# Wo's product moved into the next step of a gated attention layer, on eight Trainium2 cores

## The chip, the cores and the metric

The kernel runs on the 8 cores of one Trainium2 chip. Every core does the same work on two of the 16 sequences, with no exchange between cores. The metric is the device time of the slowest core, in microseconds (us); each measurement is the median of several runs.

## What is computed

One layer on x of 16 x 2048 x 1024: gated slot attention with four heads, then a feed-forward block, each with its residual and layer norm. Cut to what matters:

```
q, k = silu(x @ Wq), silu(x @ Wk); v = x @ Wv          # 4 heads of 256
f = log_sigmoid(x @ Wf) / 8;  s = 1 - exp(f)           # 4 heads of 64 slots
hk = hk * exp(f) + k s;  p = softmax(q hk / 16)        # recurrence over time
hv = hv * exp(f) + s v;  o = p hv
o = o * rsqrt(mean(o * o) + 1e-5) * g_norm_w
x1 = layernorm(x + o @ Wo)
hidden = x1 @ W1 + b1
act = relu(hidden + d1 * sin(theta + 0.1 * hidden))    # d1 from the phase weights
y = layernorm(x1 + act @ W2 + b2)
```

## The kernel before

A core's 4096 rows of x are 32 units of 128 rows (NU). Ahead of the loop, the weights Wq, Wk, Wv and Wf are loaded with a cast by POOL's queue, and the Q/K projections of the units 0 to 3 are done. Then one loop over steps n runs on all engines, each with its own order written out by hand, held together by semaphores. Within step n TensorE (PE) does, in this order:

- the scores K^T Q of unit n (L534, into bank 4), and between the others three or four "groups" of the Q/K projection of later units (`qk`, L470: 32 matmuls of 128 columns each). `groups(n)` deals 112 groups out evenly over 31 steps.
- the transposes of the slot weights (L543), the output of unit n-1 (L556 and L561, into banks 2 and 3), the K state update (L573, bank 7), the logits (L585 and L589, bank 6)
- the two halves of V of unit n+1 (`v_half`, L479) with the V state product (L603) between, then the gate of unit n+2 (`gate`, L485)
- eight transposes of the normalized output of unit n-1 (L617, one helper at L445) into bank 5, two of the softmax result (L623)
- Wo's first half (`wo_half`, L493, into bank 2), the cumulative sum of the gate (L489), the score weights W (L638, banks 4 and 6), and Wo's second half (bank 3).

Groups, V halves and gates share the banks 0 and 1 by turns. `NO` numbers them in the order of the program; number k goes to bank k%2, and `ge(t, s_pev, k - 1)` makes PE wait until the k-1 evictions of the numbers 0 to k-2 are done. ScalarE (ACT) makes them in the same order: SiLU for a group (L913), a copy for a V half (L919), an exponential for the gate (L924).

ACT's step: the SiLUs of the groups with the squares of the output (L963) between; the logarithm and exponential that make the root mean square (L983, L986); the eviction of V's first half (L919); the softmax exponential (L996); the layer norm of unit n-2, four operations L1003 to L1009; the eviction of V's second half (L919); the softplus (L924, L926) and the gate exponentials (L933 to L937). SiLU and exponential/logarithm live in different function tables, and a load stands ahead of the first of each kind.

VectorE (DVE) masks the scores (L730), makes -p (L687), copies the transposed slot weights (L736), finishes the layer norm statistics of unit n-2 (L740 to L745), updates the K state (L752, L756), sums the squares (L764, L769), prepares the softmax (L773 to L779), normalizes the output (L785), finishes the softmax (L791, L793), updates the V state (L804), copies the transposed output out of bank 5 (L809) and the transposed softmax (L813), adds Wo's first half to the residual (L817, L820), masks W (L825) and adds the second half (L830). POOL casts the states (L422, L427) and x1 (L434).

Transfers: POOL's queue loads x of unit n+7 with a cast to bf16 (`load_xb`, L379) into one of two buffers, and converts W1 and W2 to bf16 in DRAM in 32 pieces (`to_bf16`, L375): one a step from step 3, two a step from step 13 to 23. SP's queue transposes K of unit n+1 (L271), stores and reloads the decays (L319, L283, L284), reloads the residual x of unit n+1 (L328), transposes x of unit n+6 into one of six slots (`x_transpose`, L264), and stores x1 of unit n-2 (L339, L341). All queues take their instructions in order. In step 31 POOL loads W1 (L407) and SP transposes the first two chunks of x1 (L313); the feed-forward half starts with L655, when these are there and Wo's last half is added.

The wait of a projection group, the wait of Wo for the copy, and the end of the step:

```
k = NO["qk", m, j]
x_ready(m)
ge(t, s_pev, k - 1)
...
ge(t, s_ot, m + 1)
wo_half(m, 0, PS[2][:, 0:512])
...
wo_half(m, 1, PS[3][:, 0:512])
```

Of the kernel before, what the change touches and what calls it, by code (L numbers as in the profile page):

```python
# [30 lines left out]
def build_program():  # L31
# [31 lines left out]
    at = {"wq": 0, "wk": 8192, "wv": 16384, "qk2": 24576, "xfm": 32768, "wf": 38912, "qk0": 40960, "wo": 45056,  # L63
# [3 lines left out]
          "hvb": 75520, "x1b": 80384, "xt": 90624, "xb": 98816, "b2b": 100864, "cols": 101888, "b1c": 102080,  # L67
# [3 lines left out]
               "theta": 77056, "xb0": 61440, "wst": 82432})  # L71
    M = nc.alloc_sbuf_tensor("M", [128, 105016], BF16)
# [22 lines left out]
    xfm = lambda m, dc, n=128: vb("xfm", m % 6 * 1024 + dc * 128, n)  # L95
# [67 lines left out]
    for n in range(NU):  # L163
        for m, j in groups(n):
            NO["qk", m, j] = len(NO)
        for m in ((0, 1) if n == 0 else (n + 1,)):
            if m < NU:
                for hf in range(2):
                    NO["v", m, hf] = len(NO)
        if n + 2 < NU:  # L170
            NO["z", n + 2] = len(NO)
    ALLP = len(NO)

    def qk_done(m):

        return (NO["t", 15] if m < 4 else NO["qk", m, 3]) + 1

    def k_done(m):
        return (NO["t", 15] if m < 4 else NO["qk", m, 1]) + 1

    def v_done(m):
        return NO["v", m, 1] + 1

# [4 lines left out]
    with contextlib.ExitStack() as stack:  # L188
# [5 lines left out]
        s_xbp, s_xb = [sem("xb_first%d" % i) for i in range(4)], [sem("xb_load0"), sem("xb_load1")]  # L194
# [33 lines left out]
        s_oT, s_ot, s_a, s_x1p, s_bn, s_mv, s_nm = (sem("o_t"), sem("o_t_ev"), sem("a_mm"), sem("x1_pre"), sem("x1_bn"),  # L228
# [19 lines left out]
        def _(e):  # L248
# [9 lines left out]
            def x_transpose(m):  # L258

                if m >= 6:  # L260
                    ge(e, s_proj, v_done(m - 6))
                if m >= 8:
                    ge(e, s_xfm[m % 4], 16 * (m // 4 - 1))
                e.dma_start_transpose(out=vb("xfm", m % 6 * 1024, 1024).rearrange("p (dc t) -> p dc t", dc=8),  # L264
                                      in_=vb("xb", m % 2 * 1024, 1024)).then_inc(s_xfm[m % 4], 16)
# [40 lines left out]
            for n in range(NU + 3):  # L306
# [17 lines left out]
                m = n + 1  # L324
                if 4 <= m < NU:
                    e.wait_ge(s_st[m % 4], 16 * (m // 4))
                    ge(e, s_x1b, m - 3)
                    e.dma_start(out=XS(m % 4), in_=x_ap[m // UPS, m % UPS * 128:(m % UPS + 1) * 128, :]).then_inc(  # L328
                        s_xt[m % 4], 16)
                if n + 6 < NU:  # L330
                    e.wait_ge(s_xb[n % 2], 16 * (n // 2 + 2))
                    x_transpose(n + 6)
# [33 lines left out]
        def _(e):  # L366
# [11 lines left out]
            def load_xb(m):  # L378
                e.dma_start(out=vb("xb", m % 2 * 1024, 1024),  # L379
                            in_=x_ap[m // UPS, m % UPS * 128:(m % UPS + 1) * 128, :]).then_inc(s_xb[m % 2], 16)  # L380
# [12 lines left out]
            load_xb(5)  # L393
            e.dma_start(out=B2B, in_=b2_h.ap().rearrange("(a f) -> a f", a=1).broadcast_to([128, D])).then_inc(s_b2, 16)
            for n in range(NU + 3):
# [13 lines left out]
                for m in ((6, 7) if n == 0 else (n + 7,)):  # L409
                    if m < NU:  # L410
                        e.wait_ge(s_xfm[(m - 2) % 4], 16 * ((m - 2) // 4))
                        load_xb(m)

                for i in (range(n - 3, n - 2) if 3 <= n < 13 else range(2 * n - 16, 2 * n - 14) if 13 <= n < 24 else ()):
# [28 lines left out]
        def _(t):  # L443
# [81 lines left out]
            for n in range(NU + 3):  # L525
# [19 lines left out]
                if len(G) > 1:  # L545
                    qk(*G[1])
                m = n - 1
                if 0 <= m < NU:

                    ge(t, s_x1p, 2 * m)  # L550
# [13 lines left out]
                if len(G) > 2:  # L564
                    qk(*G[2])
# [11 lines left out]
                if len(G) > 3:  # L577
                    qk(*G[3])
                if u:
# [11 lines left out]
                    i_.then_inc(s_L, 1)  # L591
                if n == 0:
# [19 lines left out]
                m = n - 1  # L612
                if 0 <= m < NU:
                    ge(t, s_oe, 2 * m + 2)
                    ge(t, s_ot, m)
                    for i in range(8):
                        i_ = transpose(PB[5][:, i * 128:(i + 1) * 128], vb("obf", i * 128, 128), IDB, i == 0, i == 7)  # L617
                    i_.then_inc(s_oT, 1)
# [6 lines left out]
                if 0 <= m < NU:  # L625
                    ge(t, s_ot, m + 1)
                    ge(t, s_wocast, 4)
                    ge(t, s_wocp, 4)
                    wo_half(m, 0, PS[2][:, 0:512])
# [13 lines left out]
                if 0 <= m < NU:  # L643
                    wo_half(m, 1, PS[3][:, 0:512])
# [25 lines left out]
        def _(v):  # L670
# [39 lines left out]
            neg_p(0)  # L710
# [6 lines left out]
            v.scalar_tensor_tensor(trow(8), trow(6), 0.1, trow(2), ALU.mult, ALU.mult).then_inc(s_theta, 1)  # L717
            v.wait_ge(s_thT, 3)
# [4 lines left out]
            for n in range(NU + 3):  # L723
                u = n < NU
                m = n - 1
                prev = 0 <= m < NU
                if u:
# [10 lines left out]
                if 0 <= m2 < NU:  # L738
                    v.wait_ge(s_x1p, 2 * m2 + 2)
                    v.bn_stats(col(C_ST + 6, 6), XS(m2 % 4)[:, 512:1024]).then_inc(s_bn, 1)  # L740
                    v.wait_ge(s_bn, 2 * m2 + 2)
                    ge(v, s_x1, m2 - 1)
                    v.bn_aggr(col(C_MV + 2 * (m2 % 2), 2), col(C_ST, 12)).then_inc(s_mv, 1)
                    v.wait_ge(s_mv, m2 + 1)
                    v.tensor_scalar_mul(col(C_NM + m2 % 2), col(C_MV + 2 * (m2 % 2)), -1.0).then_inc(s_nm, 1)  # L745
# [14 lines left out]
                if prev:  # L760

                    v.wait_ge(s_zs, m + 1)
                    ge(v, s_u, m)
                    v.scalar_tensor_tensor(col(C_T, 4), col(C_ZS + 4 * (m % 2), 4), VD * EPS,  # L764
                                           col(C_ZS + 4 * (m % 2), 4), ALU.mult, ALU.mult).then_inc(s_t, 1)
                    v.wait_ge(s_t, m + 1)
                    v.wait_ge(s_sq, 4 * m + 4)
                    ge(v, s_lu, m)
                    v.tensor_tensor(col(C_U, 4), col(C_T, 4), col(C_SS, 4), ALU.add).then_inc(s_u, 1)  # L769
# [11 lines left out]
                if prev:  # L781
                    v.wait_ge(s_rs, m + 1)
                    ge(v, s_oT, m)
                    for g in range(2):
                        v.tensor_tensor(vb("obf", g * 512, 512).rearrange("p (h d) -> p h d", h=2),  # L785
# [298 lines left out]
```

## Time and profile before

| | us |
|---|---|
| median of 3 runs | 1638.67 |
| lowest and highest | 1636.13, 1650.01 |
| the profiled execution, its own time | 1650.63 |
| its span on core 6, the slowest | 1649.0 |
| its spans on the cores 0 to 7 | 1621.4, 1633.4, 1625.9, 1631.2, 1624.4, 1640.5, 1649.0, 1624.1 |
| PE busy, share of the span | 1520.8, 92% |
| VectorE, ScalarE, POOL busy | 764.9, 662.3, 161.1 |

The profile takes one execution and shows its slowest core. A span goes from the core's first instruction to its last; the time of the execution is a little longer. Matmuls overlap, so the duration of a group of them contains some 0.07 to 0.17 of the next; the distance between two starts is the time that one really costs PE.

### The profile page before, as it was taken

The numbers are of one execution on the slowest core, as the hardware profiler recorded it, in microseconds if no ns is written. First come the engines' busy times: TensorE is split into PE (matmuls) and PEld (weight loads), VectorE is DVE, ScalarE is ACT, GpSimd is POOL, SyncE is SP. The second block draws the span as 40 slices with busy tenths as digits, with TensorE's granted clock in tenths as the row PEclk, the third lists the DMA queues.
The fourth block names the chain that finished last, engine by engine and source line by source line (L and its number), as shares of the span: only waits on it lengthen the run. The fifth ranks groups of instructions, "written<-read, shape, count | busy, mean of one in ns | idle before, by whom it ended". The sixth has DMA issues, their size and how long they took to land.

```text
span 1649.0 us, 31886 instructions; the slowest of 8 cores (1621.4 to 1649.0 us)
## 1 busy us (share of the span) xinstructions
PE 1520.8 (92%) x10931; PEld 833.5 (51%) x10931; DVE 764.9 (46%) x1581; ACT 662.3 (40%) x1330; POOL 161.1 (10%) x213
## 2 busy tenths in 40 slices
PE   5789999998878899968999999999999999999997
PEld 2466666665656666623444444444444444444443
DVE  0155565555545555554416335244263352452542
ACT  1446565555545555533225124142152241331421
POOL 2032222221211211121000000000000000000000
PEclk9889999999989999979999999999999999999999
DMA  9786666799999944389320110211201102101101
GB/s 140 115 212 135 136 135 142 142 155 148 142 121 131 192 103 91 94 218 304 92 77 26 52 52 28 76 51 26 77 26 51 52 27 77 50 2 67 36 8 45
DMA packets 149357, 158.88 MB, mean 96 GB/s; under 512 B 108207, under 2 KB 117837, under 8 KB 148686
## 3 DMA queue, kind: packets, MB, share of 16 engines
q1 hardware_dynamic: 132894, 107.80, 28.2%
q0 software_dynamic: 16304, 49.03, 17.3%
q8 instruction: 91, 1.49, 0.4%
q14 instruction: 68, 0.56, 0.2%
HBM read 123.47 MB, written 58.75 MB: 111 GB/s over the span
## 4 chain that ended last, share of the span: by engine, by line
PE 72%; DMA 11%; SPq 4%; DVE 4%; issue 4%; ACT 3%; another core or an unknown queue 1%; POOL 1%; DVEq 0%; ACTq 0%; POOLq 0%
PE ps L665 27%; PE ps L655 26%; PE ps L470 8%; PE ps L493 5%; DMA dec<-M 5%; DMA M<-x 2%; DMA M<-x1b 2%; SPq L264 2%; PE ps L479 2%; ACT L983 1%; DVE M L809 1%; DMA M<-wo 1%; PE ps L534 1%; SPq L271 1%
## 5 line engine op out<-in xcount | busy, mean ns | idle before, releaser
L655 PE MATMUL ps<-M 128*128 128x512 bf16 x2048 | 446.1, 380 | 11.9 <-DMA M<-x1b 8.2
L665 PE MATMUL ps<-M 128*128 128x512 bf16 x2048 | 443.3, 379 | 0.0
L655 PEld LDWEIGHTS ps<-M 128*128 128x128 bf16 x2048 | 200.2, 98 | 256.6 <-issue 17.8
L665 PEld LDWEIGHTS ps<-M 128*128 128x128 bf16 x2048 | 200.4, 98 | 241.6
L879 DVE SCALAR_TENSOR_TENSOR M<-M,ps 128x512 bf16<-128x512 bf16 x256 | 190.6, 747 | 259.3 <-ACT M L1038 252.8
L1038 ACT ACTIVATE M<-ps,M 128x512 bf16<-128x512 f32 x256 | 174.3, 687 | 220.4 <-DVE M L879 177.3
L470 PE MATMUL ps<-M 128*128 128x128 bf16 x3584 | 226.8, 223 | 19.3 <-issue 16.3
L470 PEld LDWEIGHTS ps<-M 128*128 128x128 bf16 x3584 | 211.8, 100 | 26.5 <-issue 26.5
L493 PE MATMUL ps<-M 128*128 128x512 bf16 x512 | 124.8, 388 | 33.5 <-DVE M L809 33.5
L845 DVE TENSOR_TENSOR M<-ps,M 128x512 f32<-128x512 f32 x64 | 41.2, 686 | 242.0 <-PE ps L665 241.2
L479 PE MATMUL ps<-M 128*128 128x512 bf16 x512 | 122.4, 383 | 0.0
L493 PEld LDWEIGHTS ps<-M 128*128 128x128 bf16 x512 | 46.1, 99 | 89.9 <-issue 43.2
L913 ACT ACT_TABLE_LOAD x31 | 39.8, 1283 | 121.5 <-PE ps L470 121.5
L871 DVE TENSOR_SCALAR M<-M 128x512 bf16<-128x512 bf16 x256 | 88.3, 347 | 0.0
L913 ACT ACTIVATE M<-ps 128x512 bf16<-128x512 f32 x112 | 66.6, 597 | 49.8 <-PE ps L470 46.9
L1025 ACT ACTIVATE M<-M 128x1 f32<-128x1 f32 x32 | 6.5, 203 | 186.4 <-DVE M L862 186.3
L1025 ACT ACT_TABLE_LOAD x15 | 19.2, 1283 | 133.5 <-DVE M L862 133.4
L479 PEld LDWEIGHTS ps<-M 128*128 128x128 bf16 x512 | 45.8, 98 | 52.9 <-issue 7.6
L427 POOL TENSOR_SCALAR M<-M 128x256 bf16<-128x256 f32 x60 | 55.5, 931 | 146.7 <-DVE M L804 141.6
L445 PE MATMUL ps<-M 128*128 128x128 bf16 x419 | 38.0, 231 | 31.1 <-DMA M<-x 13.1
L752 DVE TENSOR_TENSOR M<-ps,M 128x512 f32<-128x512 f32 x28 | 19.4, 691 | 92.5 <-PE ps L573 92.5
L963 ACT ACTIVATE M<-ps 128x256 bf16<-128x256 f32 x128 | 49.0, 383 | 30.4 <-PE ps L561 23.9
(110 smaller groups left out, 1276.6 us busy)
## 6 DMA issues: line engine op xcount, KB each, us to landing
M<-x SPq DMA_DIRECT2D x32, 512.0 KB, 9.5
x1tm<-M SPq DMA_DIRECT2D x32, 512.0 KB, 3.6
M<-x1tm SPq DMA_DIRECT2D x32, 512.0 KB, 3.3
y<-M SPq DMA_DIRECT2D x32, 512.0 KB, 2.6
M<-x POOLq DMA_DIRECT2D x32, 256.0 KB, 6.5
x1b<-M SPq DMA_DIRECT2D x32, 256.0 KB, 2.8
w1b<-w POOLq DMA_DIRECT2D x16, 512.0 KB, 9.0
w2b<-w POOLq DMA_DIRECT2D x16, 512.0 KB, 16.4
```

The source lines that it names most:

```text
L427: e.tensor_scalar(hvb(n + 1, p * 256, 256), vf("hva", p * 256, 256), ec_u(n, p), None, ALU.mult).then_inc(s_hvb, 1)
L470: i_ = t.matmul(PS[k % 2][:, i * 128:(i + 1) * 128], vb(W, dc * 1024 + (j % 2 * 4 + i) * 128, 128), xfm(m, dc), start=i == 0 and dc == 0, ...
L479: i_ = t.matmul(PS[k % 2][:, 0:512], xfm(m, dc), vb("wv", dc * 1024 + hf * 512, 512), start=dc == 0, stop=dc == 7)
L493: i_ = t.matmul(bank, ot_u(m, i * 128, 128), WOv(i * 1024 + hf * 512, 512), start=i == 0, stop=i == 7)
L655: i_ = t.matmul(HB[g % 4], W1v(dc * 4096 + fc * 128, 128), XF(c % 2, dc * CF, CF), start=dc == 0, stop=dc == 7)
L665: i_ = t.matmul(YB[n % 2][dh], ACTB(fc * CF + tt * 128, 128), W2C(fc * 1024 + dh * 512, 512), start=fc == 0, stop=fc == 31)
L845: i_ = v.tensor_add(XS(sl)[:, dh * 512:(dh + 1) * 512], YB[n % 2][dh], XS(sl)[:, dh * 512:(dh + 1) * 512])
L871: v.tensor_scalar(ACTB(g % 32 * CF, CF), TB(g % 2), B1C(g % 32), 0.0, ALU.add, ALU.max).then_inc(s_act, 1)
L879: v.scalar_tensor_tensor(TB(g % 2), SINB(g % 2), COEF(fc), HB[g % 4], ALU.mult, ALU.add).then_inc(s_hs, 1)
L913: s.activation(qk_u(m, (1024 if j < 2 else 0) + j % 2 * 512, 512), PS[k % 2][:, 0:512], AF.Silu).then_inc(s_pev, 1)
L963: s.activation(vb("junk", 0, 256), PS[2 + g][:, p * 256:(p + 1) * 256], AF.Square, accum_out=col(C_SS + slot)).then_inc(s_sq, 1)
L1038: s.activation(SINB(g % 2), HB[g % 4], AF.Sin, scale=0.1, bias=PHASE(fc)).then_inc(s_sin, 1)
```

## The change

The loop over n has 34 instead of 35 turns; the last of the 35 was empty. The groups are dealt over 30 steps instead of 31. Buffers move in the memory map, x in feature order gets eight slots instead of six and bf16 x three instead of two.

- PE: in step n, after the second group, Wo's first half of unit n-2 into bank 5; after the K state update its second half, also into bank 5, once the first is added. The fourth group goes behind the logits, the third behind the two softmax transposes, ahead of the cumulative sum. The eight transposes of the output of unit n-1 come last in the step.
- DVE: the copy of the transposed output opens the step. The first add follows the slot weights, the second add with the statistics follows the sum of the squares; the normalized output is made late, between the copy of the transposed softmax and the mask of W. Ahead of the loop, -p of unit 0 is made behind the theta rows.
- ACT: the root mean square's two operations go behind the softmax exponential, the third group's SiLU to the step's end.
- SP and POOL: x is transposed eight units ahead and loaded nine ahead; x of unit 6 is loaded and transposed ahead of the loop; the residual of unit n is reloaded in step n, behind the transpose; one weight piece a step from 2 to 31, two in the steps 19 and 24.

```diff
-        lo, hi = (NG * min(i, NU - 1) // (NU - 1) for i in (n, n + 1))
+        lo, hi = (NG * min(i, NU - 2) // (NU - 2) for i in (n, n + 1))
...
-        for m, j in groups(n):
+        G = groups(n)
+        for m, j in G[:2] + G[3:]:
             NO["qk", m, j] = len(NO)
...
         if n + 2 < NU:
             NO["z", n + 2] = len(NO)
+        for m, j in G[2:3]:
+            NO["qk", m, j] = len(NO)
...
+        CASTS.setdefault(i + 2 - (i > 17) - (i > 23), []).append(i)
...
-            for m in range(4, 6):
-                e.wait_ge(s_xb[m % 2], 16)
+            for m in range(4, 7):
                 x_transpose(m)
...
+                for m in ((7, 8) if n == 0 else (n + 8,)):
+                    if m < NU:
+                        x_transpose(m)
+                if 4 <= n < NU:
+                    e.wait_ge(s_st[n % 4], 16 * (n // 4))
+                    ge(e, s_x1b, n - 3)
...
             load_xb(5)
+            load_xb(6)
...
# PE
                 if len(G) > 1:
                     qk(*G[1])
+                M2 = n - 2
+                if 0 <= M2 < NU:
+                    ge(t, s_ot, M2 + 1)
...
+                    wo_half(M2, 0, PS[5][:, 0:512])
                 m = n - 1
                 if 0 <= m < NU:
-                    ge(t, s_x1p, 2 * m)
+                    ge(t, s_oe, 2 * m)
...
-                if len(G) > 2:
-                    qk(*G[2])
...
-                if len(G) > 3:
-                    qk(*G[3])
+                if 0 <= M2 < NU:
+                    ge(t, s_x1p, 2 * M2 + 1)
+                    wo_half(M2, 1, PS[5][:, 0:512])
...
                     i_.then_inc(s_L, 1)
+                if len(G) > 3:
+                    qk(*G[3])
...
                     i_.then_inc(s_p2T, 1)
-                if 0 <= m < NU:
-                    ge(t, s_ot, m + 1)
...
-                    wo_half(m, 0, PS[2][:, 0:512])
+                if len(G) > 2:
+                    qk(*G[2])
...
                 if 0 <= m < NU:
-                    wo_half(m, 1, PS[3][:, 0:512])
+                    ge(t, s_oe, 2 * m + 2)
+                    ge(t, s_x1p, 2 * m)
+                    for i in range(8):
+                        i_ = transpose(PB[5][:, i * 128:(i + 1) * 128], vb("obf", i * 128, 128), IDB, i == 0, i == 7)
+                    i_.then_inc(s_oT, 1)
...
# ACT
-                if len(G) > 2:
-                    silu(*G[2])
...
-                if prev:
-                    s.wait_ge(s_u, m + 1)
-                    ge(s, s_rs, m)
-                    s.activation(col(C_LU, 4), col(C_U, 4), AF.Ln, scale=1.0 / VD).then_inc(s_lu, 1)
...
                     s.activation(vf("ee", 0, 256), vf("lb", 0, 256), AF.Exp).then_inc(s_e, 1)
+                if prev:
+                    s.wait_ge(s_u, m + 1)
+                    ge(s, s_rs, m)
+                    s.activation(col(C_LU, 4), col(C_U, 4), AF.Ln, scale=1.0 / VD).then_inc(s_lu, 1)
...
                     gate_exps(n + 2, PS[7][:, 0:256], vf("g", 0, 256))
+                if len(G) > 2:
+                    silu(*G[2])
```

## Rows read from the trace of the kernel before

**Rows 1.** The view of the cores: span and mean granted clock
```profile
core 6: 1649.0 us, clock 0.980
```

**Rows 2.** Timeline of PE, core 6: start us, us, what [idle before, releaser]
```profile
113.30 0.61 PE L534 MATMUL ps<-M 128*128 128x128 bf16 x8
...
711.18 0.61 PE L534 MATMUL ps<-M 128*128 128x128 bf16 x8 [0.41 <-DVE M L825]
...
749.39 10.91 PE L655 MATMUL ps<-M 128*128 128x512 bf16 x42 [8.20 <-DMA M<-x1b]
```

**Rows 3.** Windows of two steps: length, busy PE PEld DVE ACT POOL, clock, DMA, GB/s
```profile
213.05:232.70 19.65, 17.66 (x196) 11.80 (x195) 11.65 (x26) 11.36 (x27) 4.47 (x6) 1.00 0.66 142
232.70:252.60 19.90, 19.00 (x228) 13.60 (x228) 11.75 (x26) 11.92 (x28) 4.49 (x6) 1.00 0.84 142
```

**Rows 4.** Timeline of PE in the step with four groups
```profile
233.14 1.95 PE L470 MATMUL ps<-M 128*128 128x128 bf16 x32
234.93 0.28 PE L445 MATMUL ps<-M 128*128 128x128 bf16 x2
...
236.83 0.60 PE L556 MATMUL ps<-M 128*128 128x256 bf16 x4
...
237.68 1.96 PE L470 MATMUL ps<-M 128*128 128x128 bf16 x32
...
241.85 1.89 PE L479 MATMUL ps<-M 128*128 128x512 bf16 x8
243.67 0.41 PE L603 MATMUL ps<-M 128*64 128x256 bf16 x4
...
245.75 1.04 PE L485 MATMUL ps<-M 128*128 128x256 bf16 x8
246.62 0.72 PE L445 MATMUL ps<-M 128*128 128x128 bf16 x10
248.24 1.89 PE L493 MATMUL ps<-M 128*128 128x512 bf16 x8 [0.90 <-DVE M L809]
249.97 0.59 PE L489 MATMUL ps<-M 128*128 128x256 f32 x2
250.50 0.28 PE L638 MATMUL ps<-M 64*128 64x128 bf16 x4
```

**Rows 5.** Timeline of ACT in the step before, the middle of it
```profile
222.85 1.28 ACT L983 ACT_TABLE_LOAD   x1 [1.22 <-DVE M L769]
224.14 0.21 ACT L983 ACTIVATE M<-M 128x4 f32<-128x4 f32 x1
...
224.63 0.60 ACT L919 ACTIVATE M<-ps 128x512 bf16<-128x512 f32 x1
...
225.44 0.19 ACT L1003 ACTIVATE M<-M 128x1 f32<-128x1 f32 x1
...
227.55 0.58 ACT L919 ACTIVATE M<-ps 128x512 bf16<-128x512 f32 x1
```

**Rows 6.** Timeline of ACT in step 0
```profile
80.06 1.28 ACT L996 ACT_TABLE_LOAD   x1 [0.76 <-DVE M L779]
```

**Rows 7.** Timeline of DVE, the two masks of W
```profile
212.17 0.74 DVE L825 TENSOR_TENSOR M<-ps,M 128x256 bf16<-128x256 f32 x2
```

**Rows 8.** Windows of the step with a pause, and of part of it
```profile
504.72:528.93 24.21, 20.77 (x227) 15.31 (x227) 11.83 (x26) 11.96 (x28) 5.01 (x7) 0.93 0.92 122
514.40:518.10 3.70, 3.70 (x52) 3.70 (x50) 1.96 (x4) 1.44 (x5) 0.87 (x2) 0.60 0.58 200
```

**Rows 9.** Timeline of PE on core 6, the pause in that step
```profile
512.53 2.13 PE L470 MATMUL ps<-M 128*128 128x128 bf16 x30 [2.54 <-issue]
```

**Rows 10.** Timeline of PE on core 2, a pause
```profile
351.66 1.18 PE L470 MATMUL ps<-M 128*128 128x128 bf16 x18 [2.13 <-issue]
```

**Rows 11.** DMA issues by line: KB each, us to landing
```profile
M<-x POOLq DMA_DIRECT2D x32, 256.0 KB, 6.5
```

**Rows 12.** Timeline of SP's queue, the two transposes of x1
```profile
709.83 40.81 SPq L313 DMA_TRANSPOSE M<-x1b  x2
```

More of the change, by code:

```diff
@@ L193, in build_program @@
         s_const, s_rows, s_b2 = sem("consts"), sem("theta_rows"), sem("b2_load")
-        s_xbp, s_xb = [sem("xb_first%d" % i) for i in range(4)], [sem("xb_load0"), sem("xb_load1")]
+        s_xbp, s_xb = [sem("xb_first%d" % i) for i in range(4)], [sem("xb_load%d" % i) for i in range(3)]
         s_xT, s_xev = sem("x_t"), sem("x_t_ev")
@@ L305, in _ @@
                 e.dma_start(out=WS(i), in_=wo_h.ap()[hvc * 128:(hvc + 1) * 128, :]).then_inc(s_stg[i], 16)
-            for n in range(NU + 3):
+            for n in range(NU + 2):
                 if n == NU - 1:
@@ L393, in _ @@
             load_xb(5)
+            load_xb(6)
             e.dma_start(out=B2B, in_=b2_h.ap().rearrange("(a f) -> a f", a=1).broadcast_to([128, D])).then_inc(s_b2, 16)
-            for n in range(NU + 3):
+            for n in range(NU + 2):
                 if n == 0:
@@ L523, in _ @@
             t.wait_ge(s_d12, 3)
-            for n in range(NU + 3):
+            for n in range(NU + 2):
                 u = n < NU
@@ L717, in _ @@
             v.scalar_tensor_tensor(trow(8), trow(6), 0.1, trow(2), ALU.mult, ALU.mult).then_inc(s_theta, 1)
+            neg_p(0)
             v.wait_ge(s_thT, 3)
@@ L721, in _ @@
             v.tensor_copy(vf("b1c", 0, 32), PS[6][0:128, 0:32]).then_inc(s_d12, 1)
-            for n in range(NU + 3):
+            for n in range(NU + 2):
                 u = n < NU
@@ L781, in _ @@
                 if prev:
[L782 to L785, printed above, removed]
[L786 to L787 removed]
+                    v.wait_ge(s_zs, m + 1)
+                    ge(v, s_u, m)
+                    v.scalar_tensor_tensor(col(C_T, 4), col(C_ZS + 4 * (m % 2), 4), VD * EPS,
+                                           col(C_ZS + 4 * (m % 2), 4), ALU.mult, ALU.mult).then_inc(s_t, 1)
+                    v.wait_ge(s_t, m + 1)
+                    v.wait_ge(s_sq, 4 * m + 4)
+                    ge(v, s_lu, m)
+                    v.tensor_tensor(col(C_U, 4), col(C_T, 4), col(C_SS, 4), ALU.add).then_inc(s_u, 1)
+                if 0 <= m2 < NU:
+                    v.wait_ge(s_a, 2 * m2 + 2)
+                    v.tensor_tensor(XS(m2 % 4)[:, 512:1024], PS[5][:, 0:512], XS(m2 % 4)[:, 512:1024], ALU.add).then_inc(s_x1p, 1)
+                    v.wait_ge(s_x1p, 2 * m2 + 2)
+                    v.bn_stats(col(C_ST + 6, 6), XS(m2 % 4)[:, 512:1024]).then_inc(s_bn, 1)
+                    v.wait_ge(s_bn, 2 * m2 + 2)
+                    ge(v, s_x1, m2 - 1)
+                    v.bn_aggr(col(C_MV + 2 * (m2 % 2), 2), col(C_ST, 12)).then_inc(s_mv, 1)
+                    v.wait_ge(s_mv, m2 + 1)
+                    v.tensor_scalar_mul(col(C_NM + m2 % 2), col(C_MV + 2 * (m2 % 2)), -1.0).then_inc(s_nm, 1)
                 if u:
@@ L950, in _ @@
                 gate_exps(m, ZB[m], vf("xt", m * 256, 256))
-            for n in range(NU + 3):
+            for n in range(NU + 2):
                 u = n < NU
```

115 lines of the change are left out of this document (45 added, 70 removed).

## The prediction

> **What bounds the kernel now.** Read the spans of the cores first: core 6 is the slowest and sets the time [rows 1]; its clock mean of 0.980 leaves little to gain there. Its run was 1650.6 us for a span of 1649.0, so 1.6 us lie around the span. Then the timeline of TensorE (PE). It shows three parts. The attention steps begin with the score matmul of L534: step 2 at 113.30, step 31 at 711.18. The feed-forward half begins at 749.39 [rows 2] and runs 899.6 us to the end with PE full; nothing in it is edited. So the change can only move the 749.39.
>
> In one clean step with four groups of the Q/K projection (the 32 matmuls of L470), 232.70 to 252.60, PE works 19.00 of 19.90 us at full clock [rows 3]; the rest is the 0.90 that Wo's first matmul waits for VectorE's copy of the transposed output, L809 [rows 4]. A step with three groups lasts 19.65: less matmul, but 1.99 of waits [rows 3]. 29 clean steps (18 with four, 11 with three) would be 574 us; core 6 took 597.9 from step 2 to step 31 [rows 2]. The 24 us between are mostly PE pauses inside a projection group, where no semaphore is waited for; one of 2.54 stands in [rows 9]. PE in order is the bound, and what it gains or loses is its waits.
>
> **Wo in the next step, transposes last.** Removed: the wait for the copy, 0.90 in the step shown. The copy now opens VectorE's step while PE does scores and two groups (4.13 us, 232.70 to 236.83), and Wo's first half follows [rows 4]. The add of the first half (some 0.7 us, one VectorE pass over 512 columns of PSUM) must free bank 5 before the second half; PE has the output matmul (0.85) and the state update (0.2) to do meanwhile, 1.05 against 0.1 + 0.69 + 0.15. I cost that wait at 0; if another VectorE operation stands ahead of the add it costs up to 0.7.
>
> What the third group now waits for decides. It moves behind the gate and the transposes of L445, and takes the last number of the step. A group with number k needs k-1 evictions, so it needs the second V half evicted (the gate, k-1, may still stand in its bank). That eviction is still behind the whole layer norm on ScalarE (ACT). Count from the end of the first V half on PE to this eviction:
> - ACT sees the V half 0.17 after PE goes on (its last matmul ends 0.07 later [rows 4], and some 0.1 to start; this and the 0.15 below are my values for a semaphore's way, bounds 0.05 and 0.2).
> - Eviction of V's first half and the softmax exponential: 224.63 to 225.44, 0.81 [rows 5].
> - A table load between these two, 1.29 (222.85 to 224.14). Before, the logarithm of L983 caused it, and it ran while VectorE still prepared the softmax. The change puts the logarithm behind the exponential, so the exponential is now the first of its set after SiLU. Step 0, which has no logarithm, shows exactly this: the load on L996, started only once VectorE's L779 was ready [rows 6].
> - The two operations of the root mean square: 224.14 to 224.63, 0.49.
> - The layer norm of two units back: 225.44 to 227.55, 2.11.
> - The eviction itself 0.58, and 0.15 until PE starts.
>
> Sum 5.60 us. PE's own work in that time is the state product and second V half (243.67 to 245.75, 2.08), the gate (0.87) and two transposes (0.11) [rows 4]: 3.06. So PE idles 2.54 us before the third group, each step. The wait is on PE's in-order queue: group, cumulative sum, the W matmuls, the transposes of the output and the next step's scores stand behind it, and every other engine behind them.
>
> A second new wait is at the boundary. Wo's second half used to run while VectorE masked W (twice 0.41 overlapped, 0.74, L825 [rows 7]); now only eight transposes (0.5) do. From the start of W: 0.28 until it ends, 0.1, 0.74, 0.15 = 1.27 before the scores may start, against 0.21 + 0.5 of work: 0.55 idle.
>
> New step with four groups: scores to second group 4.13; two Wo halves 2 x 1.73; output 0.85; state, logits and one group 4.17 - 1.79 = 2.38; V half 1.82; this is 12.64. Then 5.60, the group 1.79, the cumulative sum 0.53 and 1.27: **21.8 us against 19.9**. With three groups 1.79 less, 20.0 against 19.65 (the normalization mean on VectorE may add 0.3). 112 groups now fall in 30 steps, so of steps 2 to 29 21 have four and 7 three: 21 x 21.8 + 7 x 20.0 = 598 us. Step 30 has none. Its scores to Wo, output, logits, V and the ACT chain without a gate add up to 13.7 us (its PE work without groups is about 10.5, and the softmax and masking at the end are bare, as before in step 31). Together 612 us for what took 597.9 with, and 574 without, the pauses.
>
> By the Trainium skill's page "ScalarE: Activation LUTs", section "What ACT_TABLE_LOAD costs", a switch takes about 2.66 us, a drain of 1.38 included. Here the load takes 1.28 and the next operation starts 1.29 after it, so the trace disagrees for the part after the load. By the page's figure each step would be 1.38 longer, some 39 us in all.
>
> **The clock.** A pause of the new size already exists. At 512.53 PE had idled 2.54; the granted clock then fell to 0.60 for 514.4 to 518.1, most of it at 1.2 instead of 2.4 GHz. The step took 24.21 (504.72 to 528.93), 19.65 + 2.54 + 2.0 [rows 8, 9]. On core 2 a pause of 2.13 was followed by 18 matmuls in 1.18, full rate [rows 10]. Of the eleven pauses between 2.1 and 2.7 in steps 2 to 30 of all cores, five were followed by half-rate groups; these rows are the first kind and the other. I take 12 of the 28 steps at 2.0 us, 24 us. Bounds: 0 and 28 x 2.0 = 56.
>
> **x ahead and one weight piece a step.** SP transposes x two units earlier, before the reload of the residual, and no longer waits a fresh store; PE waits for x in no clean step, so this alone is worth 0. Spreading the 32 pieces (two a step from 13 to 23 before) should thin out the pauses: of 24 us I leave 4. Bounds 0 and 24; fewer bytes a microsecond speak for the low end, that pauses of 2 us also stood in steps with one piece speaks against it. At the start x of unit 6 is loaded and transposed ahead of the first K transpose. That path is bare until the Wo pieces land; a unit's load takes 6.5 [rows 11], and it overlaps its neighbours: +3, bounds 0 and 6. VectorE's first neg_p behind the theta rows saves PE up to 5 us ahead of step 0, but then PE waits for transposed x: 0.
>
> **Into the feed-forward half.** SP's two transposes of x1 start at 709.83 [rows 12], 1.35 before step 31 starts, and PE gets the first at 749.39 after 8.20 idle [rows 2]. PE's own last work ends sooner, so the transfers set this. They follow POOL's cast of x1 in step 30; with that step short, they start 0.3 after step 31 starts: +1.65. Piece 31 (1.5 MB of traffic) now shares the stretch with W1: +2, bounds 0 and 6.
>
> **Sum.** 1650.6 - 597.9 + 612 + 24 + 4 + 3 + 1.65 + 2 = 1699. The median of the runs shown is 12 below the profiled one. That distance is of the size of core 6's pauses, which I have already taken out, so I don't take it off again: **1700 us**. Its own range: no clock loss 1675, all steps 1731, so 1670 to 1735.
>
> **Rivals.**
> - *The gap without the clock loss.* The same ACT chain, but pauses of 2.5 in a steady rhythm leave the clock up, as on core 2: 1675.
> - *The load is hidden.* If the table load is done before V's first half is ready, the detour is 4.31, the gap 1.25 and the four-group step 20.5. Gaps of 1.3 left the clock alone. 21 x 20.5 + 7 x 20.0 + 13.7 + 4 = 588, with 6.65 at the ends 1647, or 1636 to 1647 with the median's distance: no change. For it: ACT is idle before that V half. Against it: [rows 6].
> - *PE runs free (the other side).* If the third group does not meet the eviction late, a four-group step is 19.0 + 0.55 = 19.55 and a three-group one 17.8. Then 410.6 + 124.6 + 13.7 + 4 = 553 and the time is 1612: faster. It decides if V's second half is evicted within 3.06 us of the first half's end. For it speaks that today's waits are small although the layer norm stands ahead of that eviction; but today nothing needs it before the next step's first group.
> - *Worse.* Each gap drops the clock, or the load costs as the page says: 1730 to 1740.
>
> **Chances.** Forecast 0.45; gap without clock loss 0.22; load hidden 0.12; PE free 0.12; worse 0.09. A measurement tells about 1% from no change, 1622 to 1655. Faster 0.12, same 0.12, slower 0.76. The range goes from 1642, into the no-change case, to 1735.
>
> **What would show it.** After: steps of 21 to 24 us on PE, an idle of about 2.5 before every third L470 group released by ACT's L919, the table load on L996 and none on L983, about 0.5 before L534 released by L825, no wait before Wo's first half, and stretches of clock 0.5 to 0.9 in steps 2 to 29. Wrong if the third group starts right behind L445, or if steps stay below 20 us.

## The result, and the profile after

The changed kernel takes 1729.4 us (median of four runs) against 1639.2 before: ratio 1.052, with an interval of 1.045 to 1.059. Single runs can fall in a slower state, in which the cores of one die run longer at a lower clock, as did the fourth run here (1876.3, beside 1720.9, 1727.3 and 1731.5); medians count such runs, ratios do not. The profiled execution took 1720.9, its slowest core is core 7. The prediction was 1700, in a range of 1642 to 1735.

The view of the cores (span, mean granted clock), kernel after:

```profile
core 4: 1718.3 us, clock 0.959
core 5: 1717.0 us, clock 0.960
core 6: 1708.0 us, clock 0.960
core 7: 1719.3 us, clock 0.960
```

Before, core 6 had 0.980 [rows 1]. Now the eight cores are at 0.958 to 0.962. All of them fell alike, so the cause is in what they share, the program.

Timeline of TensorE, core 7, from step 2 to the feed-forward half (start us, us, what, [idle before, releaser]):

```profile
111.67 0.61 PE L542 MATMUL ps<-M 128*128 128x128 bf16 x8 [0.45 <-DVE M L838]
...
746.67 0.61 PE L542 MATMUL ps<-M 128*128 128x128 bf16 x8 [0.46 <-DVE M L838]
...
760.70 1.06 PE L542 MATMUL ps<-M 128*128 128x128 bf16 x8
...
819.02 22.33 PE L665 MATMUL ps<-M 128*128 128x512 bf16 x92 [1.16 <-DVE M L797]
```

Against [rows 2] step 2 starts 1.6 earlier. The steps 2 to 29 take 635.0, step 30 takes 14.0, and from step 31 to the feed-forward half 58.3 pass instead of 38.2. The feed-forward half itself lasts 900.3, as before (899.6).

Three windows of the same core: a four-group step, the next one, and the end of that one (length, busy PE, PEld, DVE, ACT, POOL, granted clock, DMA share, GB/s):

```profile
271.69:295.32 23.63, 20.78 (x226) 14.69 (x227) 11.49 (x27) 12.53 (x29) 4.47 (x6) 0.93 0.65 122
295.32:317.40 22.08, 19.24 (x226) 13.58 (x227) 11.47 (x27) 11.73 (x29) 4.47 (x6) 1.00 0.53 117
308.50:317.40 8.90, 6.06 (x64) 4.15 (x63) 4.04 (x12) 6.39 (x16) 3.85 (x5) 1.00 0.29 89
```

The same 226 matmuls take 19.24 in one step and 20.78 in the other, and the clock is 1.00 in one and 0.93 in the other. At 1.00 all of them run at 2.4 GHz, at 0.93 a part of them at 1.2. A four-group step is 22.1 at full clock; 18 of core 7's 21 were longer, up to 24.5, most of them 23.7. A three-group step is 20.3; on the other cores two or three of the seven were 21.6 to 22.0.

Now the place that the prediction is about, timeline of TensorE in the step from 247.77 on:

```profile
255.09 1.89 PE L501 MATMUL ps<-M 128*128 128x512 bf16 x8 [0.20 <-DVE M L756]
...
260.77 0.41 PE L619 MATMUL ps<-M 128*64 128x256 bf16 x4
...
264.32 0.27 PE L453 MATMUL ps<-M 128*128 128x128 bf16 x2 [0.44 <-DVE M L808]
266.54 2.86 PE L478 MATMUL ps<-M 128*128 128x128 bf16 x32 [1.95 <-ACT M L929]
269.20 1.16 PE L497 MATMUL ps<-M 128*128 128x256 f32 x2
...
271.69 0.61 PE L542 MATMUL ps<-M 128*128 128x128 bf16 x8 [0.40 <-DVE M L838]
```

and ScalarE beside it:

```profile
260.99 0.60 ACT L929 ACTIVATE M<-ps 128x512 bf16<-128x512 f32 x1 [1.13 <-PE ps L487]
261.61 1.28 ACT L997 ACT_TABLE_LOAD   x1
262.90 0.42 ACT L997 ACTIVATE M<-M 128x256 f32<-128x256 f32 x1
...
264.68 1.24 ACT L1017 ACTIVATE M<-M 128x1024 f32<-128x1024 f32 x1
265.82 0.58 ACT L929 ACTIVATE M<-ps 128x512 bf16<-128x512 f32 x1
```

Read the two together. V's first half is out of PE at 260.77 (the state product starts). ScalarE evicts it, loads a table, does the exponential, the root mean square and the whole layer norm, and evicts V's second half at 265.82; only then may the third group (L478) start, at 266.54. That is 5.77 us, where 5.60 were worked out. PE stands for 1.95 of them, and 0.44 just before. ScalarE is idle for 1.13 ahead of the first eviction, but the load does not use this time: it runs when the exponential is next. The third group then takes 2.86 instead of 1.95.

The view of waits, TensorE, sums over core 7 (us, times, longest):

```profile
PE ps L478 <- ACT M L929: 57.8, 28, 2.1
PE ps L501 <- DVE M L756: 20.0, 4, 19.3
PE ps L453 <- DVE M L808: 16.5, 31, 5.3
PE ps L542 <- DVE M L838: 13.8, 30, 1.0
```

28 waits of the third group, one a step, are 58 us. The pause shown above is one of the shorter ones: most are 2.1, with 0.28 ahead of the softmax transposes. The second row has one wait of 19.3. It stands at the end, in step 33, the last one; SP's queue and VectorE there, core 7:

```profile
762.33 46.10 SPq L321 DMA_TRANSPOSE M<-x1b  x2
808.59 0.45 SPq L338 DMA_DIRECT2D M<-x  x1
```

```profile
813.46 0.69 DVE L756 TENSOR_TENSOR M<-ps,M 128x512 f32<-128x512 f32 x1 [22.23 <-DMA M<-x]
```

The change moves the reload of unit n's residual from step n-1 to step n. In step 31 SP first issues the two transposes of x1 for the feed-forward half, 46.1 us, and unit 31's residual comes behind them. VectorE cannot add Wo's first half without it, and PE's second half waits for that add.

### The profile page after: what moved, and what is told of

It is laid out like the page before. It is cut to its first block, busy times and chain, and to the rows that moved or that the text cites. A ratio compares the mean times of both kernels' runs of the same rounds, so it can differ in the third digit from the quotient of the medians.

```text
span 1719.3 us, 31915 instructions; the slowest of 8 cores (1708.0 to 1719.3 us)
## 1 busy us (share of the span) xinstructions
PE 1551.3 (90%) x10931; PEld 855.8 (50%) x10931; DVE 759.2 (44%) x1581; ACT 669.4 (39%) x1330; POOL 161.4 (9%) x213
## 4 chain that ended last, share of the span: by engine, by line
PE 77%; ACT 6%; issue 6%; SPq 4%; DMA 4%; DVE 2%; another core or an unknown queue 1%; POOL 1%; ACTq 0%; DVEq 0%; POOLq 0%
PE ps L675 26%; PE ps L665 25%; PE ps L478 13%; PE ps L501 6%; SPq L321 3%; DMA M<-x 3%; PE ps L487 2%; ACT L997 2%; PE ps L497 1%; PE ps L542 1%; ACT M L929 1%; DVE M L838 1%; DMA M<-wo 1%; ACT M L997 1%
## 5 line engine op out<-in xcount | busy, mean ns | idle before, releaser
L665 PEld LDWEIGHTS ps<-M 128*128 128x128 bf16 x2048 | 200.3, 98 | 250.5 <-issue 12.1
L675 PEld LDWEIGHTS ps<-M 128*128 128x128 bf16 x2048 | 200.4, 98 | 241.6
L478 PE MATMUL ps<-M 128*128 128x128 bf16 x3584 | 243.4, 232 | 63.9 <-ACT M L929 57.8
L478 PEld LDWEIGHTS ps<-M 128*128 128x128 bf16 x3584 | 228.2, 105 | 68.5 <-issue 68.4
L855 DVE TENSOR_TENSOR M<-ps,M 128x512 f32<-128x512 f32 x64 | 41.2, 686 | 241.9 <-PE ps L675 241.2
L501 PE MATMUL ps<-M 128*128 128x512 bf16 x512 | 127.6, 394 | 22.1 <-DVE M L756 20.0
L501 PEld LDWEIGHTS ps<-M 128*128 128x128 bf16 x512 | 47.6, 100 | 73.7 <-issue 31.1
L453 PE MATMUL ps<-M 128*128 128x128 bf16 x419 | 44.2, 236 | 38.8 <-DVE M L808 16.5
L756 DVE TENSOR_TENSOR M<-ps,M 128x512 f32<-128x512 f32 x32 | 22.1, 692 | 118.1 <-PE ps L501 95.8
L838 DVE TENSOR_TENSOR M<-ps,M 128x256 bf16<-128x256 f32 x64 | 24.3, 420 | 111.3 <-PE ps L644 111.2
L487 PEld LDWEIGHTS ps<-M 128*128 128x128 bf16 x512 | 46.3, 98 | 52.6 <-issue 7.1
```

The costliest lines, as they stand in the source:

```text
L478: i_ = t.matmul(PS[k % 2][:, i * 128:(i + 1) * 128], vb(W, dc * 1024 + (j % 2 * 4 + i) * 128, 128), xfm(m, dc), start=i == 0 and dc == 0, ...
L487: i_ = t.matmul(PS[k % 2][:, 0:512], xfm(m, dc), vb("wv", dc * 1024 + hf * 512, 512), start=dc == 0, stop=dc == 7)
L501: i_ = t.matmul(bank, ot_u(m, i * 128, 128), WOv(i * 1024 + hf * 512, 512), start=i == 0, stop=i == 7)
L665: i_ = t.matmul(HB[g % 4], W1v(dc * 4096 + fc * 128, 128), XF(c % 2, dc * CF, CF), start=dc == 0, stop=dc == 7)
L675: i_ = t.matmul(YB[n % 2][dh], ACTB(fc * CF + tt * 128, 128), W2C(fc * 1024 + dh * 512, 512), start=fc == 0, stop=fc == 31)
```

## The experiments

Experiments 1 to 4 undo the suspected costs one at a time and together. Each group of four experiments was run on another chip, always beside the kernel before, whose median was 1639.2 beside the changed kernel, 1644.0 in 1 to 4, 1641.4 in 5 to 8 and 1649.1 in 9 to 12. Every ratio is to the kernel before on the same chip, so from one group to another the ratios compare better than the times.

**1. The reload ahead of the transposes of x1.** Rival: the transposes set the end, whatever stands ahead.

```diff
                 if n == NU - 1:
+                    reload(n)
                     e.wait_ge(s_proj, ALLP)
```

> The changed kernel, but in step 31 SP reloads the residual of unit 31 ahead of the two transposes of x1. Theory: VectorE's add of unit 31 waits for that reload, which stands behind 46 us of transposes in SP's queue, and the feed-forward half waits for the add. Then its start comes 14 to 17 us earlier (from 58 to 41 to 44 us after step 31 starts) and the time is 1729 - 15 = 1714; the steps 2 to 29 stay at 20.3 to 23.7 us. Rival: the x1 transposes and W1 set the start anyway, and the wait for the residual is only the last of several that end together: within 4 us of the changed kernel.

Measured: 1715.0, ratio 1.044 (1.039 to 1.048), 14 us under the changed kernel. On core 1 the feed-forward half starts 41.2 after step 31 (766.80 to 808.02), and now it is a transfer that releases it, as on six of the eight cores (on the other two it is still VectorE):

```profile
802.12 3.57 PE L504 MATMUL ps<-M 128*128 128x512 bf16 x8 [0.94 <-DVE M L759]
808.02 52.35 PE L668 MATMUL ps<-M 128*128 128x512 bf16 x234 [2.33 <-DMA M<-x1b]
```

The reload cost some 14 us, and 41.2 (39.8 to 44.2 over the cores) is what the prediction had without it (41.9).

**2. The table load alone.** A one-column exponential, whose result nobody reads, goes ahead of the eviction of V's first half, so that the load falls into ScalarE's idle time.

```diff
                     silu(*G[3])
+                if 0 < n < NU:
+                    s.activation(col(90 + n % 2), vf("cbias", 1, 1), AF.Exp)
```

> The changed kernel plus one exponential of a 128x1 constant on ACT ahead of the eviction of V's first half, so that the table load runs while ACT idles. Theory: the table load is 1.29 us of the 5.8 us detour on which the third group waits. The pause of PE before the third group falls from 2.4 (0.44 + 1.95) to some 1.1 us, four-group steps take 20.8, three-group steps 20.1 (there the normalization mean is next), and the granted clock stays at full after it: steps 2 to 29 take 579 instead of 635 us, the time is 1673. Rival one: the clock falls of the four-group steps come from the mix of short matmuls and not from the pause: then steps stay over 22 and the time is over 1700. Rival two: the load was covered anyway: no change.

Measured: 1679.0, ratio 1.023 (1.020 to 1.027): 47 us saved by the ratios, 50 by the medians, with an instruction of 0.2. From step 4 on the four-group steps are 20.6 to 21.4 on all cores, nearly all 20.9, 1.2 less than the 22.1; what still varies from core to core are the three-group steps (20.0 to 21.9). In step 2 three cores took 27 to 31, with a pause of PE on two of them. TensorE, core 4, a four-group step and the three-group step after it:

```profile
221.00 1.95 PE L478 MATMUL ps<-M 128*128 128x128 bf16 x32 [1.40 <-ACT M L929]
...
241.13 1.95 PE L478 MATMUL ps<-M 128*128 128x128 bf16 x32 [2.02 <-ACT M L929]
```

So the load was worth 1.2 a four-group step, and with the pause shortened the clock stayed up there as well.

**3. The eviction alone.** ScalarE evicts V's second half and makes the softplus ahead of the layer norm, which nobody waits for. The table load stays where the change put it.

```diff
+                if n + 1 < NU:
+                    v_evict(n + 1, 1)
+                if n + 2 < NU:
...
+                    softplus(n + 2, PS[NO["z", n + 2] % 2][:, 0:256], vf("e", 0, 256), vf("g", 0, 256))
                 m2 = n - 2
...
-                if n + 1 < NU:
-                    v_evict(n + 1, 1)
```

> The changed kernel, but ACT evicts V's second half and makes the softplus ahead of the layer norm (the same instructions in another order). Theory: the layer norm's 2.1 us is the other part of the detour; the eviction then comes some 3.5 us after V's first half, PE waits 0.4 at the softmax transposes and about 0.1 before the third group, four-group steps take 19.9, three-group steps 18.3, with no clock fall: steps 2 to 29 take 546 us, the time is 1640. Rival: PE waits for VectorE's softmax result (L808) instead, the pause of 0.44 grows as ACT's wait shrinks, and steps stay above 21: over 1670.

Measured: 1633.6, ratio 0.993 (0.990 to 0.997), 96 us under the changed kernel. Steps are 19.9 and 18.1 to 18.3, with no fall of the clock, and the third group waits for nothing: the waits of the view that belong to it are gone. The long wait at the end stays (16.4 to 23.2 over the cores here, 12.4 to 19.5 in the changed kernel).

**4. Both, 1 and 3.**

> The two edits of e1 and e3 together. Theory: they add up, 1729 - 89 - 15 = 1625, a ratio of 0.991 to the kernel before. Rival: with the faster steps PE ends its own work sooner and the transfers set the start of the feed-forward half; the residual edit is then worth its full 15 or a bit more, but pauses of PE by instruction fetches, which longer steps had hidden, come back with 5 to 20 us: 1630 to 1645.

Measured: 1624.6, ratio 0.989 (0.986 to 0.993). The time is the one expected (1625), but on top of experiment 3 the reload is worth 9 us by the medians, not 14. A step of it (core 2):

```profile
247.21 0.27 PE L456 MATMUL ps<-M 128*128 128x128 bf16 x2 [0.28 <-DVE M L811]
247.43 1.95 PE L481 MATMUL ps<-M 128*128 128x128 bf16 x32
249.22 0.65 PE L500 MATMUL ps<-M 128*128 128x256 f32 x2
...
251.09 0.61 PE L545 MATMUL ps<-M 128*128 128x128 bf16 x8 [0.45 <-DVE M L841]
```

The waits left are 0.28, 0.45 and at most 0.2 for Wo's add; 19.0 of work and these make 19.9.

**5. Is the group's new place at fault?** Kernel 4 with the third group, its number and its SiLU back at their old places.

```diff
-        for m, j in G[:2] + G[3:]:
+        for m, j in G:
...
+                if len(G) > 2:
+                    qk(*G[2])
                 if u and has_next(n):
```

> The kernel of e4, but the third group stands where it stood before the change (behind the output, SiLU between the squares). Theory: it is the order on ACT and not the group's new place that cost the time; the new place is even worth something, since the group covers the softplus and only waits for an eviction. Back in its old place nothing stands between the softmax transposes and the cumulative sum, which then waits for the softplus, some 1.1 us more than in e4: steps of 20.8 instead of 19.9, the time 1625 + 25 = 1650. Rival: the group's move was the mistake; then e5 is at or below e4, 1600 to 1625.

Measured: 1652.5, ratio 1.005 (1.002 to 1.008), 26 us over kernel 4 by the ratios, 28 by the medians. Steps are 20.9 and 19.1, 1.0 longer, since the group no longer covers two short waits (core 2). On six cores four to six of the four-group steps are 22.2 to 22.9, as the clock falls after these waits:

```profile
231.95 0.27 PE L454 MATMUL ps<-M 128*128 128x128 bf16 x2 [0.28 <-DVE M L809]
233.07 0.67 PE L498 MATMUL ps<-M 128*128 128x256 f32 x2 [0.84 <-ACT M L937]
234.46 0.93 PE L454 MATMUL ps<-M 128*128 128x128 bf16 x8 [0.50 <-DVE M L832]
235.18 1.06 PE L543 MATMUL ps<-M 128*128 128x128 bf16 x8
```

The new place is good by itself. It was ScalarE's order, left behind the layer norm, that made it dear.

**6. The dealing of the weight pieces.** Kernel 4 with two pieces a step from 13 to 23, as before.

```diff
-        CASTS.setdefault(i + 2 - (i > 17) - (i > 23), []).append(i)
+        CASTS.setdefault(i + 3 if i < 10 else (i + 16) // 2, []).append(i)
```

> The kernel of e4 with the weight pieces dealt as before the change: one a step from 3 to 12, two a step from 13 to 23. Theory: the pauses of PE inside projection groups in steps 13 to 23 come with the two pieces a step, and their absence in e3 and e4 comes from the new dealing. Then they are back: single steps of 21 to 27 us in that stretch, 5 to 20 us on the slowest core, the time 1630 to 1645. Rival: x ahead and SP's new order took them away (or longer steps did); then e6 is within 4 us of e4.

Measured: 1614.7, ratio 0.983 (0.976 to 0.990), not slower but, if anything, 10 us faster. The pauses in which PE waits for no semaphore did not come back: none of 1.4 us or more in the steps 2 to 30 of eight cores, where the kernel before has 28. So two pieces a step are not enough to cause them. Of the 10 us some 4 can be placed: at the end, where no piece is left to share the stretch, the feed-forward half starts 39.7 to 39.9 after step 31 on all cores (40.2 to 43.9 in kernel 4), released by VectorE and not by a transfer, and is 1 to 3 us shorter. Core 1:

```profile
715.18 15.05 PE L668 MATMUL ps<-M 128*128 128x512 bf16 x69 [1.16 <-DVE M L800]
```

Two cores have one long step each, 26.1 and 23.2; experiment 12 shows of what kind.

**7. Kernel 4 with the early table load of experiment 2.**

> The kernel of e4 plus the early table load of e2. Theory: the wait of the softmax transposes for VectorE (L808, 0.29 to 0.5 a step) goes, as the softmax exponential comes 1.3 us earlier; steps of 19.5, the time 1625 - 10 = 1615. Rival: in three-group steps ACT has no idle time for the load ahead of V, and the wait at the step's end (L838) grows by what the other one loses: within 4 us of e4.

Measured: 1609.1, ratio 0.980 (0.974 to 0.985), 15 us under kernel 4 where 10 were expected; steps 19.4 and 18.0.

**8. Kernel 7, and the first group ahead of the scores,** so that it covers the wait for W's mask at the step's end.

```diff
+                if n and len(G) > 0:
+                    qk(*G[0])
                 if u:
```

> The kernel of e7, and PE does the first group ahead of the scores. Theory: the wait of the scores for the masked W (0.45 to 0.8 a step, L838) is then covered by the group's 1.79 us: another 14 us, the time 1601. Rival: the scores' product is masked, used and freed 1.8 us later, the slot weights' copy and the first add on VectorE slip behind it, and Wo's second half waits for its add: within 4 us of e7.

Measured: 1600.3, ratio 0.975 (0.971 to 0.979), 9 us under kernel 7 where 14 were expected; steps 18.9 to 19.7, most 19.4, and 18.0. Its four runs lie within 1.6 us.

**9. Is it the pause that takes the clock?** The changed kernel with 30 matmuls of 128 columns in the pause, into bank 5, which nothing reads at that time. They wait for the add that frees this bank. The result is the same, so the pause is only filled.

```diff
                     i_.then_inc(s_p2T, 1)
+                if 0 <= M2 and len(G) > 2:
+                    ge(t, s_x1p, 2 * M2 + 2)
+                    for i in range(30):
+                        t.matmul(PS[5][:, 0:128], IDB, IDB, start=True, stop=True)
```

> The changed kernel, and PE does 30 matmuls of 128 columns into bank 5, which nothing reads, between the softmax transposes and the third group, some 1.7 us inside its pause of 1.95. Theory: the waits stay, only the idleness goes; if it is the pause that takes the clock down, four-group steps are 22.1 throughout instead of mostly 23.7, steps 2 to 29 take 606 instead of 635 us and the time is 1729 - 28 = 1701. Rival: the clock falls for another reason (the small matmuls of the step's end, or the die's load): the time stays at 1720 to 1735.

Measured: 1689.1, ratio 1.026 (1.020 to 1.032). TensorE and a window of a step on core 4:

```profile
256.61 1.84 PE L637 MATMUL ps<-M 128*128 128x128 bf16 x30
258.86 1.95 PE L478 MATMUL ps<-M 128*128 128x128 bf16 x32 [0.42 <-ACT M L933]
```

```profile
262.51:284.94 22.43, 20.82 (x254) 15.27 (x257) 11.46 (x27) 12.53 (x29) 4.48 (x6) 1.00 0.59 126
```

The third group starts no earlier, and PE does more, yet the time falls by 40 us (43 by the ratios): from step 3 on nearly every four-group step is now 21.8 to 22.4 and nearly every three-group step 20.2 to 20.5. Steps 2 to 29 sum to 606 instead of core 7's 635, so the clock had cost 29 there; on the other cores these steps took 636.5 to 641.5, so it had cost 31 to 36. With the 8 by which the profiled run of the changed kernel was below its median, this covers the 40.

**10. The new dealing of pieces alone, in the kernel before.**

> The kernel before with the new dealing of the weight pieces alone (one a step from 2 to 31, two in 19 and 24). My old theory, weakened by e6: the two pieces a step cause PE's pauses inside groups; then they go, minus 5 to 20 us in the steps, plus 4 to 5 at the start of the feed-forward half, where the last pieces now share the transfers: 1625 to 1635. Rival, by e6: the dealing takes no pause away in the stretch, and only costs at the feed-forward start: the kernel before plus 0 to 6, 1640 to 1648.

Measured: 1640.9, ratio 0.997 (0.994 to 1.001): no change. 18 pauses of 1.4 us or more are left of 28, and they are shorter (32 us in all against 71, eight cores together), but at the end PE waits longer for x1: the feed-forward half starts 39.4 to 43.2 after step 31 instead of 34.6 to 38.2.

**11. x six units ahead again,** two bf16 buffers, and its transpose behind the reload of the residual, in kernel 6.

```diff
+                if 4 <= n < NU - 1:
+                    reload(n)
+                if n + 6 < NU:
+                    x_transpose(n + 6)
```

> The kernel of e6 (old dealing of the pieces) with x again six units ahead: two bf16 buffers, six slots in use, the transpose of unit n+6 behind the reload of the residual, x of unit 6 not loaded ahead of the loop. Theory: x further ahead and transposed first keeps SP's and POOL's queues from standing still behind each other in steps 13 to 23, and the pauses inside groups and late decays come with that; they are back, the time 1615 + 5 to 20. Rival: the two units have no effect, and the pauses of before came from another place (the reload of the residual right behind the store of its slot): within 4 us of e6.

Measured: 1638.0 (single runs 1620.3, 1629.5, 1646.4 and 1651.1). The ratio goes by the lower two and is 0.987 (0.978 to 0.997) against 0.983 (0.976 to 0.990) for kernel 6. The intervals overlap, so the loss of 5 to 20 that was expected is not shown beyond the noise. Four pauses came back, on three cores. SP and PE of core 2:

```profile
458.58 28.84 SPq L274 DMA_TRANSPOSE M<-M  x1
487.72 1.96 SPq L293 DMA_DIRECT2D M<-dec  x1
```

```profile
487.84 0.48 PE L455 MATMUL ps<-M 128*128 128x128 bf16 x3 [11.81 <-issue]
```

One transpose of x (median 5.3 in the kernel before) holds the queue for 28.8 us, and PE stands for 11.8 in the middle of eight transposes until just after it ends. The kernel before has the same picture, core 6:

```profile
460.74 23.35 SPq L264 DMA_TRANSPOSE M<-M  x1
```

```profile
484.63 0.48 PE L470 MATMUL ps<-M 128*128 128x128 bf16 x3 [7.95 <-issue]
```

Over all cores 25 of the 28 pauses before overlap an x transpose, though those take only a quarter of the time; in kernel 10 it is 15 of 18, here 3 of 4.

The traces also show what such a pause ends with. The view of the transfers of core 6, kernel before, windows 456 to 457 and 482 to 483 (packets, MB, share of 16 engines):

```profile
q8 instruction: 1, 0.02, 8.4%
q8 instruction: 1, 0.02, 5.8%
```

Queue 8 moves 16 KB at a time, one such packet every 11.3 us in the median, and none starts between these two, during most of which time the x transpose above runs. The second ends at 483.36, and PE goes on 1.27 later. In the kernel before 27 of the 28 pauses end 0.98 to 1.58 us after a packet of queue 8 has ended; by chance one in twenty would. In kernel 10 all 18 end so after a packet of this queue or of queue 14, the other one called instruction, here 2 of 4. Of the 144 packets of queue 8 that start during an x transpose of the kernel before, 4 start in its first quarter and 105 in its second half. So PE most likely stands because its next instructions have not arrived. This is read from times that coincide; no run moves these packets.

**12. Kernel 8 with the old dealing of pieces.**

> The kernel of e8 with the old dealing of the pieces. Theory: e6 gained 10 us on e4, about 5 of them at the start of the feed-forward half (39.8 instead of 42.5 us after step 31 starts, and its first chunk at full clock); with the faster steps of e8 the transfers matter as much: 1600 - 6 = 1594. Rival: e6's gain was luck of the first steps: 1600.

Measured: 1605.0, ratio 0.975 (0.970 to 0.981): nothing gained on kernel 8. The end is better (39 after step 31), but six of the eight cores have a step of 24 to 27 among the steps 20 to 23. They are no pauses inside a group. On core 2, VectorE's update of the K state (L775) and SP:

```profile
505.72 0.69 DVE L775 TENSOR_TENSOR M<-M 128x512 f32<-128x512 f32 x1 [7.72 <-DMA M<-dec]
```

```profile
491.10 0.32 SPq L292 DMA_DIRECT2D M<-dec  x1
...
496.57 9.15 SPq L280 DMA_TRANSPOSE M<-M  x1
```

The decays, issued at 491.10 and 491.47, land only 14.4 and 16.5 us later, and the K transpose takes 9.2 instead of the usual 1.5. The two long steps of kernel 6 show the same wait (6.17 on its core 1). After step 2 VectorE waits more than 1 us for the decays in the kernels 6 (3 times over eight cores) and 12 (10 times) alone. So the old dealing has a price in these two, by late decays. The kernel before and kernel 11 have this dealing too, and no such wait. Kernel 8, with the change's own dealing, is the best version: the changed kernel with ScalarE's order, the place of one reload, an early table load and the first group's place edited.

## Why the prediction was right or wrong

The sum of 1699 against core 7 of the profiled run of 1720.9, term by term:

| term | predicted | profile after |
|---|---|---|
| start, to step 2 | +3 | -1.6 |
| steps 2 to 29 at full clock | 598 | 606 |
| clock | 24 | 29 |
| pauses left | 4 | 0 |
| step 30 | 13.7 | 14.0 |
| step 31 to the feed-forward half | 41.9 | 58.3 |
| feed-forward half | 899.6 | 900.3 |

- **The third group's wait: right, and shown.** 5.77 us for 5.60, the load on the softmax exponential in all 31 steps and none on the logarithm. Experiment 3 takes the wait away by ScalarE's order alone, experiment 2 only the load. The steps were 0.3 longer than worked out (22.08 for 21.83, 20.29 for 20.04): 0.17 in this detour and 0.08 from the cumulative sum to the next scores. The wait of Wo's second half for its add, costed at 0, was 0.18 to 0.28 in 3 of 28 steps and nothing in the others.
- **The clock: right in kind, and near in size for a reason that was off.** Experiment 9 shows that the pause takes it. But 18 of core 7's 21 four-group steps paid, 1.6 each, and none of its three-group steps, where 12 of 28 at 2.0 were taken. On the other cores the clock cost 31 to 36. The price from [rows 8] belonged to another stretch of the step; here the low clock ends in the third group or at the latest in the transposes of the output behind it.
- **Into the feed-forward half: wrong.** The step that failed is "PE's own last work ends sooner, so the transfers set this". PE's own last work ended later, since the residual that its last add needs was itself a transfer, queued behind the 46 us of transposes. The prediction costed the reload only for the clean steps ("this alone is worth 0") and never asked for its place in step 31. It missed 16.4, and experiment 1 gives 14 of them back; without it the term stands at 41.2. The transposes also start 1.6 after step 31 starts, where 0.3 was worked out.
- **The pauses: the number nearly right, the reason at most a part.** They went away, but the dealing of the pieces is not what keeps them away: with the old dealing they stay away (experiment 6). In the old kernel the new dealing leaves 18 of 28, though less than half of their time (10). They go with transposes of x; x transposed ahead of the reload, eight units early, is what the changed kernel and the kernels 4, 6, 7, 8 and 12 have in common, with two such pauses at most each. But experiment 11, which undoes this, brings only four back, so something else in the change, which no run isolates, keeps most of the 28 away. That PE then stands for its instructions is likely (experiment 11), and not shown by a run.
- **The start: off by 5, not tested.** Steps 0 and 1 together take 42.7 to 52.3 on the cores of the two profiles, before and after, so a term of 3 is below what these profiles can tell.
- **The sum.** The time lies in the range since this had room for every step to lose its clock (32 above the 24 taken), of which 5 were used on core 7, and the 16.4 that were missed fitted in. That room was not meant for them, so this is luck.
- **The rivals.** "The load is hidden" was priced 1647 from steps of 20.5. Experiment 2 made it true: 20.9, three-group steps that still fell in clock, and the late end, 1679. "PE runs free" was priced 1612 from steps of 19.55 and 17.8; experiment 3 made it true with 19.9, 18.1 and the late end, 1634, and without that end (kernel 4) 1625.
- **The table load.** Here the load starts at 261.61 and the exponential at 262.90, 1.29 later, as before the change. By the Trainium skill's page "ScalarE: Activation LUTs", section "What ACT_TABLE_LOAD costs", a drain of 1.38 us belongs to each switch; by its figures, moving the load out of the path would save about 2.7 a step, an estimate. The measured saving of experiment 2 is 1.2 at full clock, and in all 62 loads of core 7's loop the next operation starts 1.29 after the load does, so the trace disagrees for the drain.

## What to carry to other kernels

When work moves on one engine, follow the release of its buffer on the others: the group moved by a few instructions on PE, and the eviction that frees its bank stood behind a layer norm that nobody needed. Read the last turn of a loop by itself, since a 512 KB load that is harmless behind a short instruction cost 14 us behind two long transposes. And a function table is loaded only when the first function of the set is next in order, so an idle engine in front of it helps only if an instruction of that set stands there.

## What the runs showed that was not expected

- The length of the last pause alone does not tell whether the clock falls. On core 7 the third group after 1.95 idle ran at a granted clock of 0.64 (2.86 instead of 1.95 us, much of it at 1.2 GHz), and after 2.10 idle, in the step that ends at 317.40, at 1.00. In kernel 5 waits of 0.28, 0.84 and 0.50 close behind each other were followed by 4.41 us at 0.61 (234.46 to 238.87). At 1.40 (kernel 2) no four-group step fell from step 4 on. Thirty matmuls of waste kept the clock: 40 us were won by doing more.
- DMA transposes can hold their queue for long: 46.1 us for the two of x1 at the end, 1 MB each, and 23.4 and 28.8 for one unit's x of 256 KB, where 5.3 is the median. During these two PE stood inside a group of matmuls with no semaphore to wait for (7.95 and 11.81 us), until 1.27 us after a 16 KB packet on the queue called instruction had ended.
